# Eleven tables looked up instead of twelve, 64 gathers instead of 62, a new order behind them, and the last block's z in three parts

**Profile.** How to read it: one execution, slowest core, us unless ns; L and a number is a source line. 1 busy time by engine, 2 the same in 40 slices (tenths; PEclk the granted TensorE clock), 3 DMA queues, 4 the chain that set the end, 5 groups by cost and what they waited for, 6 DMA issues and landing times.

```text
span 104.0 us, 3447 instructions
## 1 busy us (share of the span) xinstructions
PE 97.1 (93%) x1456; PEld 79.1 (76%) x1456; DVE 64.3 (62%) x158; ACT 62.7 (60%) x117; POOL 65.1 (63%) x74
## 2 busy tenths in 40 slices
PE   4998999999999999999999978999999999896992
PEld 3745677788887778686878867989889979795980
DVE  5289989999989899999999006206220460107201
ACT  5079999999999999799992027026103524202230
POOL 6877787777777777777777777777777740000000
PEclk9999999999999999999999999999999999999999
DMA  1689886747858999951121312222112210000000
GB/s 33 216 253 309 331 271 139 285 145 214 289 115 316 380 338 380 340 199 50 50 57 50 68 52 57 57 61 65 38 58 68 62 52 6 0 6 0 0 6 1
DMA packets 7921, 14.08 MB, mean 135 GB/s; under 512 B 2561, under 2 KB 4865, under 8 KB 7906
## 3 DMA queue, kind: packets, MB, share of 16 engines
q1 hardware_dynamic: 5922, 9.80, 28.7%
q0 software_dynamic: 1984, 4.07, 13.1%
HBM read 13.85 MB, written 0.00 MB: 133 GB/s over the span
## 4 chain that ended last, share of the span: by engine, by line
PE 63%; DVE 12%; DMA 12%; SPq 6%; issue 3%; ACT 3%; DVEq 0%; ACTq 0%
PE gram L480 12%; PE emb L434 12%; DMA raw<-in_small 12%; PE emb L439 12%; PE hid L509 11%; DVE hot L359 4%; PE emb L450 4%; DVE lo L353 3%; PE tail L524 2%; DVE raw L384 2%; PE hid L524 2%; PE emb L494 2%; SPq L200 2%; PE tail L532 2%; ACT hi L247 2%
## 5 line engine op out<-in xcount | busy, mean ns | idle before, releaser
L236 POOL DMA_INDIRECT got<-in_tbl,idx x62 | 63.2, 1019 | 18.8 <-issue 18.8
L359 DVE TENSOR_SCALAR hot<-sids,rowid 128x512 fp32r<-128x512 int16 (+1 forms) x80 | 34.3, 468 | 2.0 <-DMA sids<-in_small_ids 2.0
L434 PE MATMUL emb<-hot,hi 128*128 128x512 f32 x94 | 29.0, 413 | 0.8 <-DVE hot L359 0.7
L439 PE MATMUL emb<-hot,lo 128*128 128x512 f32 x94 | 25.8, 392 | 0.0
L434 PEld LDWEIGHTS emb<-hot,hi 128*128 128x128 f32 x94 | 17.1, 189 | 8.4 <-DVE hot L359 5.0
L353 DVE TENSOR_TENSOR lo<-raw,hi 128x372 fp32r<-128x372 f32 (+1 forms) x42 | 21.4, 514 | 2.1 <-ACT hi L247 2.1
L439 PEld LDWEIGHTS emb<-hot,lo 128*128 128x128 f32 x94 | 17.7, 188 | 3.5
L247 ACT ACTIVATE hi<-raw 128x1024 fp32r<-128x1024 f32 (+3 forms) x15 | 13.9, 939 | 4.3 <-DMA raw<-in_small 4.3
L384 DVE STREAM_TRANSPOSE raw<-gram 128x416 f32<-128x416 f32 x8 | 4.5, 595 | 18.7 <-PE gram L480 18.7
L270 ACT ACTIVATE square<-sids,negrow 128x512 f32<-128x512 int16 (+1 forms) x24 | 15.6, 704 | 0.0
L259 ACT ACTIVATE et<-emb 128x512 f32<-128x512 f32 (+2 forms) x16 | 9.2, 573 | 8.7 <-PE emb L450 8.7
(11 more groups left out here) (37 smaller groups left out, 54.2 us busy)
## 6 DMA issues: line engine op xcount, KB each, us to landing
raw<-in_small SPq DMA_DIRECT2D x6, 512.0 KB, 5.1
raw<-in_small SPq DMA_DIRECT2D x4, 640.0 KB, 7.6
sids<-in_small_ids SPq DMA_DIRECT2D x12, 128.0 KB, 4.6
got<-in_tbl,idx POOLq DMA_INDIRECT x62, 4.8
raw<-in_small SPq DMA_DIRECT2D x3, 256.0 KB, 5.4
w1s<-in_w SPq DMA_DIRECT2D x1, 768.0 KB, 9.2
w2s<-in_w SPq DMA_DIRECT2D x1, 512.0 KB, 10.5
raw<-in_small SPq DMA_DIRECT2D x2, 128.0 KB, 3.8
```

What stands on the lines that cost most here:

```text
L236: pool.indirect_dma_start(got[:, sum(GATHERED[:c]) + q, :], None, tables[ORDER[q]][:, :], bass.IndirectOffsetOnAxis(idx[:, c, ORDER[q]:ORD ...
L359: nc.vector.tensor_scalar(hot[:, n % HOTS, 0:WIDTH[t]], sids[:, t % RAWS, COLS[t]], rowid[:, KINDS.index(CHUNKS[t]), ch:ch + 1], None, ALU ...
L434: nc.tensor.matmul(bank, hi[:, t % SPLITS, ch * D:(ch + 1) * D], hot[:, (DONE[t] - CHUNKS[t] + ch) % HOTS, 0:WIDTH[t]], start=(ch == 0), s ...
L439: last = nc.tensor.matmul(bank, lo[:, t % SPLITS, ch * D:(ch + 1) * D], hot[:, (DONE[t] - CHUNKS[t] + ch) % HOTS, 0:WIDTH[t]], start=False ...
```

**Timings so far.**

| | before |
|---|---|
| time, median of 3 runs | 106.05 us (104.51 to 106.28) |
| profiled execution: time / span | 105.79 us / 104.0 us |
| TensorE matmul (PE) busy | 97.1 us (93%) |
| TensorE weight load (PEld) busy | 79.1 us (76%) |
| VectorE (DVE) busy | 64.3 us (62%) |
| ScalarE (ACT) busy | 62.7 us (60%) |
| GpSimd (POOL) busy | 65.1 us (63%) |
| chain that ended last | PE 63%, DVE 12%, DMA 12%, SyncE's queue 6%, issue 3%, ACT 3% |

**Task.**

```python
e = jnp.stack([tbl_0[ids[:, 0]], tbl_1[ids[:, 1]],
...
               tbl_26[ids[:, 26]]], axis=1)          # (512, 27, 128)
dot = jnp.einsum('bnd,bmd->bnm', e, e)
idx = np.array([i * 27 + j for j in range(1, 27) for i in range(j)])
z = dot.reshape(512, 27 * 27)[:, idx]
h = jnp.concatenate([z, dense_ctx], axis=1)          # (512, 367)
h = jnp.maximum(h @ W_top1 + b_top1, 0.0)            # (512, 512)
h = jnp.maximum(h @ W_top2 + b_top2, 0.0)            # (512, 256)
y = h @ W_top3
```

**Change tried.** The table that was looked up for two blocks is now gathered for all four, and the eleventh becomes the last look-up; its bank is copied in two pieces (block 0, then the rest). The groups of gathered embeddings and the work behind the look-ups take a new order on TensorE, ScalarE and VectorE. For the last block, VectorE's predicated copy of z is cut into three parts, each transposed by itself into a PSUM bank of its own and copied by ScalarE (parts 0 and 2) or VectorE (part 1); both relus of layer 2 of block 2 go to ScalarE.

```diff
...
 TP = P
-NS = 12
+NS = 11
 SMALL = ([f for f in range(NF) if ROWS[f] == 1000] + [f for f in range(NF) if ROWS[f] == 1250])[:NS]
...
 SLOT = [ORDER.index(f) for f in SMALL]
-COLS = [slice(0, BATCH)] * (NS - 1) + [slice(2 * P, BATCH)]
+COLS = [slice(0, BATCH)] * NS
 WIDTH = [cols.stop - cols.start for cols in COLS]
...
 GROUP = 4
-GATHERED = [NB + 1] * 2 + [NB] * 2
+GATHERED = [NB] * BLOCKS
 GROUPS = [[list(range(q, min(q + GROUP, GATHERED[c]))) for q in range(0, GATHERED[c], GROUP)]
...
 NG = [len(groups) for groups in GROUPS]
-BEFORE = {2: (0, 0), 4: (0, 1), 5: (0, 2), 7: (0, 3), 8: (1, 0), 9: (1, 1), 10: (1, 2)}
+BEFORE = {2: (0, 0), 4: (0, 1), 5: (0, 2), 6: (0, 3), 7: (1, 0), 8: (1, 1)}
 LAST = NS - 1
...
 EMB_USES = ([use for t in range(LAST) for use in ([BEFORE[t]] if t in BEFORE else []) + [t]]
-            + [(1, 3), (2, 0), (2, 1), "z0", (2, 2), (2, 3), "z1", (3, 0), (3, 1), "z2", (3, 2), (3, 3), (3, 4), "z3"])
+            + [(1, 2), (1, 3), (2, 0), (2, 1), "z0", (2, 2), (2, 3), "z1", (3, 0), "z2", (3, 1), (3, 2), (3, 3), (3, 4), "z3"])
 DVE_COPIES = [(3, NG[3] - 1)]
...
 DIAGONALS = 6
+PARTS = [(0, 5), (5, 10), (10, FOLDS)]
+Z_LAST = BLOCKS - 1
+ZT_ON_ACT = [0, 2]
 GCOLS = LANES // 2 * ND
...
+        def last_zt(n):
+            return emb[(USE[f"z{Z_LAST}"] + n) % EBANKS][:, 0:P]
+
         def uses_copied(engine, uses):
...
         folded, z_made = sem("folded"), sem("z_made")
-        zt_full, zt_copied = sem("zt_full"), sem("zt_copied")
+        zt_full, zt_copied, zt_copied_act = sem("zt_full"), sem("zt_copied"), sem("zt_copied_act")
         h1_full, h1_made = sem("h1_full"), sem("h1_made")
...
                     sp.dma_start(b2s[:, :], b2).then_inc(vec_in, 16)
-            sp.wait_ge(runs_used, RUNS_DONE[LAST - 1])
+            sp.wait_ge(runs_used, RUNS_DONE[LAST])
             sp.dma_start(z[:, :, NPAIR:ZW], dense.rearrange("(p c) d -> p c d", c=BLOCKS)).then_inc(dense_in, 16)
...
-            def copy_small(t):
+            def copy_small(t, cols=slice(0, BATCH)):
                 act.wait_ge(runs_used, RUNS_DONE[t])
-                pairs = slice(COLS[t].start // 2, COLS[t].stop // 2)
-                nc.scalar.activation(et[:, pairs, SLOT[t], :], look_up_bank(t).rearrange("p (b two) -> p b two", two=2),
-                                     ACT.Copy
+                pairs = slice(cols.start // 2, cols.stop // 2)
+                nc.scalar.activation(et[:, pairs, SLOT[t], :],
+                                     look_up_bank(t)[:, cols].rearrange("p (b two) -> p b two", two=2), ACT.Copy
                                      ).then_inc(last_copied if t == LAST else emb_copied, 1)
...
+            def relu_2_both(c):
+                relu_2(c)
+                act.wait_ge(h2_full, 2 * c + 2)
+                nc.scalar.activation(h2t[:, 1, :], hid2[1], ACT.Relu, bias=b2s[:, 1:2]).then_inc(h2_high_made, 1)
+
+            def copy_zt_part(c, n):
+                k, rows = KCH[n]
+                act.wait_ge(zt_full, c + n + 1)
+                nc.scalar.activation(zt[0:rows, n, :], last_zt(n)[0:rows, :], ACT.Copy
+                                     ).then_inc(zt_copied_act, 1)
+
             act.wait_ge(rows_made, 2 * len(KINDS))
...
             act.wait_ge(vec_in, 48)
+            copy_small(LAST, slice(0, P))
+            copy_small(LAST, slice(P, BATCH))
+            copy_group(1, 2)
             copy_group(1, 3)
...
             fold_first(0)
-            copy_small(LAST)
             copy_group(2, 1)
...
             relu_2(0)
             relu_1(1, 0)
-            relu_1(1, 1)
             copy_group(3, 0)
             fold_first(2)
+            relu_1(1, 1)
             relu_2(1)
             copy_group(3, 1)
             relu_1(2, 0)
             copy_group(3, 2)
+            copy_group(3, 3)
             relu_1(2, 1)
-            copy_group(3, 3)
             fold_first(3)
-            relu_2(2)
+            relu_2_both(2)
+            copy_zt_part(3, 0)
+            copy_zt_part(3, 2)
             relu_1(3, 0)
             relu_1(3, 1)
             relu_2(3)
...
                     ).then_inc(dots_made, 1)
                 dve.wait_ge(dots_made, 2 * c + 2)
                 dve.wait_ge(folded, c + 1)
-                nc.vector.copy_predicated(z_lines(c), upper[:, :, :].bitcast(I32),
-                                          dots[:, ND - 1:FOLDS - 1:-1, NF - 1::-1]).then_inc(z_made, 1)
+                for a, b in PARTS if c == Z_LAST else [(0, FOLDS)]:
+                    nc.vector.copy_predicated(z_lines(c)[:, a:b, :], upper[:, a:b, :].bitcast(I32),
+                                              dots[:, ND - 1 - a:ND - 1 - b:-1, NF - 1::-1]).then_inc(z_made, 1)
...
             def copy_zt(c):
                 dve.wait_ge(zt_full, c + 1)
...
                 for n, (k, rows) in enumerate(KCH):
                     nc.vector.tensor_copy(zt[0:rows, n, :], zbank[0:rows, n * P:(n + 1) * P]).then_inc(zt_copied, 1)
...
+
+            def copy_zt_middle(c):
+                dve.wait_ge(zt_full, c + 2)
+                nc.vector.tensor_copy(zt[:, 1, :], last_zt(1)).then_inc(zt_copied, 1)
...
             dve.wait_ge(consts, 2)
             dve.wait_ge(vec_in, 48)
...
             relu_2_high(0)
             copy_y(0)
             make_z(2)
+            copy_zt(2)
             relu_2_high(1)
-            copy_zt(2)
             copy_y(1)
             copy_last_group(3)
             make_z(3)
-            relu_2_high(2)
-            copy_zt(3)
+            copy_zt_middle(3)
             copy_y(2)
             relu_2_high(3)
             copy_y(3)
...
             def enter_block(c):
                 uses_copied(pe, BLOCK_USES[c])
-                if c == 2:
-                    pe.wait_ge(last_copied, 1)
+                if c < 2:
+                    pe.wait_ge(last_copied, c + 1)
                 if c:
                     pe.wait_ge(dots_made, 2 * c)
...
             def transpose_z(c):
                 if c == 0:
                     pe.wait_ge(dense_in, 16)
-                pe.wait_ge(z_made, c + 1)
                 n = USE[f"z{c}"]
                 zbank = emb[n % EBANKS]
                 uses_copied(pe, n - EBANKS + 1)
                 for n, (k, rows) in enumerate(KCH):
-                    last = nc.tensor.transpose(zbank[0:rows, n * P:(n + 1) * P], z[:, c, k:k + rows],
-                                               ident[:, :])
-                last.then_inc(zt_full, 1)
+                    if n == 0 or c == Z_LAST:
+                        pe.wait_ge(z_made, c + n + 1)
+                    into = last_zt(n) if c == Z_LAST else zbank[:, n * P:(n + 1) * P]
+                    last = nc.tensor.transpose(into[0:rows, :], z[:, c, k:k + rows], ident[:, :])
+                    if n == len(KCH) - 1 or c == Z_LAST:
+                        last.then_inc(zt_full, 1)
...
             def layer_1_part(c, m):
                 half, i = divmod(m, 2)
-                if c == 0 and m == 2:
-                    pe.wait_ge(last_copied, 1)
                 if c and i == 0:
                     pe.wait_ge(h1_made, 2 * (c - 1) + half + 1)
                     if half == 0:
                         pe.wait_ge(h2_high_made, c)
                 for n, (k, rows) in enumerate(KCH):
-                    if m == 0:
-                        pe.wait_ge(zt_copied, len(KCH) * c + n + 1)
+                    if m == 0 and c == Z_LAST and n in ZT_ON_ACT:
+                        pe.wait_ge(zt_copied_act, ZT_ON_ACT.index(n) + 1)
+                    elif m == 0:
+                        pe.wait_ge(zt_copied, len(KCH) * c + (1 if c == Z_LAST else n + 1))
                     last = nc.tensor.matmul(hid[half][:, i, 0:P], w1s[0:rows, n, m * P:(m + 1) * P],
                                             zt[0:rows, n, :], start=(n == 0), stop=(n == len(KCH) - 1))
                 if i == 1:
...
                     look_up_run(t, run)
...
             pe.wait_ge(gram_cleared, 1)
-            look_up_run(LAST, 0)
+            for run in range(len(RUNS[LAST])):
+                look_up_run(LAST, run)
+            transpose_group(1, 2)
             some_dots(0, 0)
             some_dots(0, 1)
-            look_up_run(LAST, 1)
+            transpose_group(1, 3)
             some_dots(0, 2)
-            transpose_group(1, 3)
+            transpose_group(2, 0)
             some_dots(0, 3)
-            transpose_group(2, 0)
-            look_up_run(LAST, 2)
             transpose_group(2, 1)
             pe.wait_ge(w1_in, 16)
             pe.wait_ge(w2_in, 16)
...
             some_dots(1, 0)
             transpose_z(0)
             some_dots(1, 1)
-            layer_1(0, 0)
+            layer_1_part(0, 0)
+            some_dots(1, 2)
+            layer_1_part(0, 1)
+            transpose_group(2, 2)
             layer_1_part(0, 2)
-            some_dots(1, 2)
             some_dots(1, 3)
-            transpose_group(2, 2)
+            layer_1_part(0, 3)
             transpose_group(2, 3)
-            layer_1_part(0, 3)
```

(11 more changed lines are left out.)

**After the run.** The edit cost 4.4% of the run time.

The changed kernel takes 110.05 us (median of ten runs, 109.18 to 111.40), the kernel before 105.57 us beside it: a ratio of 1.044, 95% interval 1.0385 to 1.0494. It is slower. The profiled execution took 109.06 us with a span of 107.3 us (105.79 and 104.0 before). TensorE's busy time is the same, 97.2 us for 97.1, though a look-up of 20 matmuls is gone.

A forecast was written before the change was run, and what follows sets the result against it. The prediction took GpSimd's gathers to bound the start of the last block's dots. A gain of 0.3 us there, less 0.1 us more at the end, summed to 0.2 us less: 105.8 us, range 104.3 to 107.0.

The forecast's parts named there:

- TensorE would reach the last block's dots some 3 us sooner: Ahead of the last dots: look-up (2.4 us) off TensorE, transposes (0.2 us) added, layer 2's first half for block 2 moved behind.
- The gathers hold the end, dots from 89.6 us: Last block: two more GpSimd gathers, the last landing at 88.8 us, limit the gain at the dots to 0.3 us.
- The end costs 0.1 us more: Behind the last dots: three-part z saves 0.4 us, but 0.9 us of layer 2 and ScalarE's relus precede; net 0.1 us more.
- The way to slower: At the end: ScalarE's two relus and two copies delay layer 1 by 0.9 us, gathers late; 107.2 us; over 2% slower: 0.07.
- The sum: Whole kernel: 0.2 us less, 105.8 us, range 104.3 to 107.0; chance 0.81 of staying within 2%.

The follow-up runs named there:

- The new end alone: Kernel before with only the three-part z, block 2's layer 2 relus on ScalarE and its first half behind the last dots: 105.31 us, ratio 1.003.

**Why the prediction was wrong.**

**The main cause.** The changed kernel is slower because TensorE runs out of code among the dots. Its instructions come in blocks of 256. It stood still 1.45 us at the start of such a block and then 1.08 us in a bare wait for VectorE's folds; at the end of that wait its granted clock fell from 2.4 to 1.2 GHz, for 6.8 us (64.2 to 71.0 us), and a second hole of 1.27 us, at the start of the next block, fell into this stretch. The time from the first dots to the last block's first dots, "the stage", went from 33.2 to 36.8 us. Ten empty 128x256 matmuls put in the bare wait kept the clock up; the holes were then 0.68 and 0.40 us, the stage was back at 33.2 us, and the kernel went from 109.63 to 107.53 us, although the look-ups ahead of the stage ended 2.5 us later in that trace. That the code sets the pace shows on the kernel before, with the clock up throughout: 256 instructions more, with 1.5 us of work, made its stage 4.0 us longer, while 12 instructions with 1.4 us of work made it 1.6 us longer. In the changed kernel, half of one sample block's dots replaced by six wide matmuls of about the same duration, 244 instructions less, brought the stage to 32.3 us and the kernel to 106.02 us, level with the kernel before; the clock stayed up there, so code and clock both have a part in this.

**How the pace of the code is read.** From one block boundary to the end of the hole at the next it took 3.2 to 4.3 us for 23 of the 25 holes of over 0.1 us in the ten traces of this case, and 5.7 to 5.8 us for two, both the second hole of the changed kernel (traced twice). The trace also has the code's transfers, 16 KiB each, on the instruction queue: all 25 holes ended 1.26 to 1.51 us behind the end of a transfer (at 62.03 us behind 60.59 us and at 67.76 us behind 66.44 us in the changed kernel), so TensorE went on when code had come. A quarter of a block's dots, 128 instructions, takes 0.74 us; a stretch of dots uses up a block in 1.5 us. The kernel before went through the six blocks from 58.1 to 81.0 us in 3.8 us each, and began four of the six that followed 58.1 us 1.28 to 1.34 us behind a transfer, as close as in the holes: its stage was already about as fast as its code. The Trainium skill, in "Runtime: NRT & Kernel Launch", section "Instruction fetch mechanics", says that code is refilled in blocks of 256 instructions (16 KiB), which agrees (12 transfers, 0.20 MB, on the instruction queue), and that crossing a boundary is "mostly hidden", which does not hold here.

**Step by step.**

- *"TensorE would reach the last block's dots some 3 us sooner"*: this step failed. It took the look-up's 2.4 us and layer 2's 0.9 us, both from rows, as time that TensorE would get back. Busy share was read as work that bounds. In the stage the work did shrink by about 2.4 us (1.7 us of look-up behind the first dots and 0.9 us of layer 2 out, 0.2 us of transposes in), but the look-up also gave the code time to come, with 40 instructions in 2.4 us: empty matmuls of that length in its old places kept the clock up and gave a stage of 34.3 us. With 40 instructions more ahead of everything else, which moved the block boundaries, the clock stayed at full speed and the stage still took 33.3 us: holes and the bare wait (2.75 us in all) had eaten the gain without any help of the clock. With the clock low it took 36.8 us.
- *The gathers hold the end, dots from 89.6 us* (its own terms add up to 89.5 us): the gathers ran as forecast (last start 85.83 us for 86.3 us), but TensorE came later than they did, so this bound never acted. It did act in the run with 244 instructions less, where the transposes waited 0.36 us for a gather and the dots began at 91.11 us.
- *The end costs 0.1 us more*: from the first fold transpose to layer 1 it took 2.79 us, 2.87 us before, with 0.9 us more of layer 2 in it. The new end alone, on the kernel before, took 105.31 us for 105.37 us. The size was right to 0.2 us.
- *The way to slower*, ScalarE's queue of relus and copies holding layer 1 back at the end, was the wrong one: the end did not grow. The page before held the right one in two places: "issue" as 3% of the chain, and an idle time of 1.1 us ahead of the dots, the larger part of it put down to "issue". I read neither as a stall of the code.
- *The sum*: 105.8 us predicted, 104.3 to 107.0, and 110.05 measured. The term that was missing, holes and clock together, is 6 us in the stage: 36.8 us for an estimated 30.8 us (33.2 less 2.4) that the smaller work alone would have given. By the run with ten empty matmuls in the wait, about 2.4 us of this remain with the clock up (33.2 for 30.8), and the other 3.6 us are the low clock with the longer holes. With 40 instructions put ahead the idle stretches were 1.05 us shorter in all and the stage 3.5 us, so an estimate for the low clock by itself is 2.4 us.

**What stays open.** Why the code of the second hole came only 5.7 us behind the boundary in both traces of the changed kernel was not tried. Its transfer started late, 0.97 us behind the end of the wait for the folds in both (65.05 us behind 64.08 us, 64.70 us behind 63.73 us) and 5.4 and 5.2 us behind the start of the transfer before; with ten empty matmuls in the wait it started 4.1 us behind that one (65.18 us behind 61.13 us). The bare wait may thus hold up the code too, but no run isolates this. A program with the same order and its code laid out anew was not tried either.

**What to carry to other kernels.**

Count instructions as well as time: where a stretch of small matmuls uses 256 instructions in less time than a block of code takes to come (here about 3.8 us), removing work from that stretch buys idle time, and the way on is fewer instructions or long matmuls mixed in. An idle time put down to "issue" in the middle of operations that wait for nothing is a sign of it, and it moves with the code when a few instructions are put ahead. Look at the granted clock behind short waits that stand close together: here stops of 1.45 and 1.08 us were followed by 6.8 us at half the clock, and empty work in the wait was cheaper than the wait.

**What the hardware showed besides.**

In five of the seven altered kernels' traces the look-ups ended 2.0 to 3.2 us later (57.6 to 58.9 us for 55.7), and in these five, whose edits lie elsewhere, VectorE's one-hots and GpSimd's gathers ran in step and slower. The timeline of VectorE and that of GpSimd in the run with 40 instructions put ahead of everything else:

```profile
46.84 0.53 DVE L374 TENSOR_TENSOR lo<-raw,hi 128x372 fp32r<-128x372 f32 x1
47.30 1.07 DVE L380 TENSOR_SCALAR hot<-sids,rowid 128x512 fp32r<-128x512 int16 x2
48.29 0.53 DVE L374 TENSOR_TENSOR lo<-raw,hi 128x372 fp32r<-128x372 f32 x1
```

```profile
46.58 1.15 POOL L242 DMA_INDIRECT got<-in_tbl,idx  x1 [0.30 <-issue]
```

and in the changed kernel:

```profile
46.30 0.54 DVE L374 TENSOR_TENSOR lo<-raw,hi 128x372 fp32r<-128x372 f32 x1
46.76 0.88 DVE L380 TENSOR_SCALAR hot<-sids,rowid 128x512 fp32r<-128x512 int16 x2
47.55 0.54 DVE L374 TENSOR_TENSOR lo<-raw,hi 128x372 fp32r<-128x372 f32 x1
```

```profile
47.12 0.95 POOL L242 DMA_INDIRECT got<-in_tbl,idx  x1 [0.30 <-issue]
```

VectorE's round of one subtraction and two one-hots and GpSimd's gather with the idle time ahead of it are both 1.25 us long in the changed kernel. In the five traces both take 1.45 us (one of the two one-hots 0.69 us instead of 0.48, the gather 1.15 instead of 0.95), for seven to twelve rounds until the last table is done. At 0.2 us a round that is 1.4 to 2.4 us of the 2.0 to 3.2 us. That they stay together because they are equally long is my reading; what starts it was not tried. The Trainium skill, in "SBUF — State Buffer", section "Who interferes with whom", says that VectorE and GpSimd share a pair of ports that one of them locks for a whole instruction; these rows agree with it, since both grew by 0.2 us, but no run here isolates the port.
